# Whole 32-bit operands for attention scores and weighted values, and a later first join, in a fused attention and expert kernel

## The edit

Queries, keys, values and transposed probabilities are no longer kept as high and low parts but once, as float32. The scores of a block are one float32 product instead of a float32r product with 192 columns and one with 96, and need one slot of PSUM instead of two; VectorE scales and masks them in one operation instead of two. The weighted values of a pair of query blocks are one float32 product of 256 columns instead of three float32r ones. The subtractions on VectorE for these four operands go, and ScalarE's copy releases TensorE directly. The values are stored and loaded once instead of in two parts. In the first pass, ScalarE joins the first expert tile's planes after the copy of the first transposed probabilities in step 1, not ahead of step 1. The projections, the experts and the output projection stay as they were.

```diff
-        kT_both = sb("kT", [P, 2, NB, KCOLS], f32r)
-        kT = kT_both[:, 0, :, :], kT_both[:, 1, :, :]
-
-        v_both = sb("v", [P, NB, 2, TB, 2, HD], f32r)
-        v = v_both[:, :, 0, :, :, :], v_both[:, :, 1, :, :, :]
-        qT = pair("qT", [P, NB, NQ, HG, QB])
+        kT = sb("kT", [P, NB, KCOLS])
+
+        v = sb("v", [P, NB, TB, 2, HD])
+        qT = sb("qT", [P, NB, NQ, HG, QB])
         w_v = w_e, w_o
-        v_new = [h[:, 1, :, :, :].rearrange("p j h q -> p (j h q)").rearrange("p (s n) -> p s n", s=VS) for h in qT]
+        v_new = qT[:, 1, :, :, :].rearrange("p j h q -> p (j h q)").rearrange("p (s n) -> p s n", s=VS)
...
-        pT = pair("pT", [P, 2, HG, W])
+        pT = sb("pT", [P, 2, HG, W])
...
-        p_main, p_small = p_scores[:, :, 0, 0:KW], p_scores[:, :, 1, 0:KW]
+        p_tiles = p_scores[:, :, 0, 0:KW]
...
-                for part in range(2):
-                    sp.dma_start(v_rows[part, t * P:(t + 1) * P, h * 512:(h + 1) * 512],
-                                 F(v_new[part])[:, n % VS, :]).then_inc(v_kept[n % VS], 16)
+                sp.dma_start(v_rows[t * P:(t + 1) * P, h * 512:(h + 1) * 512], v_new[:, n % VS, :]).then_inc(v_kept[n % VS], 16)
...
-                rows = v_rows[:, b * NTOK:(b + 1) * NTOK, bass.ds(g * HD, HD)].rearrange("h (c p) d -> p h c d", p=P)
-                dst = F(v_both)[:, b, :, :, :, :]
-                for h in range(2):
-                    sp.dma_start(dst[:, h, :, 1, :], rows[:, h, :, :]).then_inc(v_in[b], 16)
-                    sp.dma_start(dst[W:P, h, :, 0, :], rows[0:W, h, :, :]).then_inc(v_in[b], 16)
-                    for c in arriving[:len(arriving) * h]:
-                        sp.wait_ge(xg_in[c], g * (16 * XG_BUF.count(c)) + 16)
-                    sp.dma_start(dst[0:W, h, 1:TB, 0, :], rows[W:P, h, 0:TB - 1, :]).then_inc(v_in[b], 16)
+                rows = v_rows[b * NTOK:(b + 1) * NTOK, bass.ds(g * HD, HD)].rearrange("(c p) d -> p c d", p=P)
+                dst = v[:, b, :, :, :]
+                sp.dma_start(dst[:, :, 1, :], rows).then_inc(v_in[b], 16)
+                sp.dma_start(dst[W:P, :, 0, :], rows[0:W, :, :]).then_inc(v_in[b], 16)
+                for c in arriving:
+                    sp.wait_ge(xg_in[c], g * (16 * XG_BUF.count(c)) + 16)
+                sp.dma_start(dst[0:W, 1:TB, 0, :], rows[W:P, 0:TB - 1, :]).then_inc(v_in[b], 16)
...
-                    nc.scalar.copy(kT[0][:, b, W:KCOLS], src[:, :]).then_inc(item_hi, 1)
+                    nc.scalar.copy(kT[:, b, W:KCOLS], src[:, :]).then_inc(item_out, 1)
                 else:
-                    nc.scalar.copy(qT[0][:, b, :, n, :],
-                                   src[:, :].rearrange("p (j q) -> p j q", j=NQ)).then_inc(item_hi, 1)
-
-            def v_hi_half(n):
+                    nc.scalar.copy(qT[:, b, :, n, :],
+                                   src[:, :].rearrange("p (j q) -> p j q", j=NQ)).then_inc(item_out, 1)
+
+            def v_half(n):
 
                 act.wait_ge(v_mm, n + 1)
                 if n >= VS:
-                    act.wait_ge(v_kept[n % VS], 32 * (n // VS))
-                nc.scalar.copy(v_new[0][:, n % VS, :], p_item[n % 2][:, :]).then_inc(v_hi, 1)
+                    act.wait_ge(v_kept[n % VS], 16 * (n // VS))
+                nc.scalar.copy(v_new[:, n % VS, :], p_item[n % 2][:, :]).then_inc(v_out, 1)
...
-            def a_step(g, s, last):
+            def a_step(g, s, last, joining=False):
                 mine = items_in(s, last)
                 ahead = int(s in OUT_AHEAD)
                 for half, i in mine[:ahead]:
                     item(g, half, i)
                 if 1 <= s <= T:
                     act.wait_ge(pt_mm, unit(g, s))
-                    nc.scalar.copy(pT[0][:, :, :, :].rearrange("p j h q -> p (j h q)"),
-                                   p_pt[:, :]).then_inc(pt_hi, 1)
+                    nc.scalar.copy(pT[:, :, :, :].rearrange("p j h q -> p (j h q)"), p_pt[:, :]).then_inc(pt_out, 1)
+                if joining:
+                    rows_joined(g, 0, last)
+                    rows_hi(g, 0)
...
-            rows_joined(0, 0, False)
-            rows_hi(0, 0)
+            a_step(0, 1, False, True)
             with act.Fori(0, G - 1) as g:
-                for s in range(1, STEPS):
+                for s in range(2, STEPS):
                     a_step(g, s, False)
-                a_step(g + 1, 0, False)
-            for s in range(1, STEPS):
+                for s in range(2):
+                    a_step(g + 1, s, False)
+            for s in range(2, STEPS):
                 a_step(G - 1, s, True)
...
-            def item(g, half, i):
-                kind, n = ITEM[i]
-                b = half % 2
-                src = p_item[(half * NI + i) % 2]
-                dve.wait_ge(item_hi, nth(g, half, i) + 1)
-                if kind == "k":
-                    nc.vector.tensor_tensor(kT[1][:, b, W:KCOLS], src[:, :], F(kT[0])[:, b, W:KCOLS],
-                                            ALU.subtract).then_inc(item_out, 1)
-                else:
-                    nc.vector.tensor_tensor(qT[1][:, b, :, n, :], src[:, :].rearrange("p (j q) -> p j q", j=NQ),
-                                            F(qT[0])[:, b, :, n, :], ALU.subtract).then_inc(item_out, 1)
-
-            def v_lo_half(n):
-
-                dve.wait_ge(v_hi, n + 1)
-                nc.vector.tensor_tensor(v_new[1][:, n % VS, :], p_item[n % 2][:, :], F(v_new[0])[:, n % VS, :],
-                                        ALU.subtract).then_inc(v_out, 1)
...
-                            nc.vector.scalar_tensor_tensor(scores[:, 0:2, :], p_small[:, 0:2, :], SCALE, mask[:, 0:2, :],
+                            nc.vector.scalar_tensor_tensor(scores[:, 0:2, :], p_tiles[:, 0:2, :], SCALE, mask[:, 0:2, :],
                                                            ALU.mult, ALU.add)
-                            nc.vector.scalar_tensor_tensor(scores[:, 2:4, :], p_small[:, 2:4, :], SCALE,
+                            nc.vector.scalar_tensor_tensor(scores[:, 2:4, :], p_tiles[:, 2:4, :], SCALE,
                                                            mask[:, 2:3, :].to_broadcast([P, 2, KW]),
-                                                           ALU.mult, ALU.add).then_inc(s_masked, 1)
+                                                           ALU.mult, ALU.add).then_inc(s_read, 1)
...
-                            nc.vector.scalar_tensor_tensor(scores, p_small, SCALE, mask[:, 2:3, :].to_broadcast([P, 4, KW]),
-                                                           ALU.mult, ALU.add).then_inc(s_masked, 1)
-                        dve.wait_ge(s_masked, unit(g, s + 1))
-                        nc.vector.scalar_tensor_tensor(scores, p_main, SCALE, scores, ALU.mult, ALU.add
-                                                       ).then_inc(s_read, 1)
+                            nc.vector.scalar_tensor_tensor(scores, p_tiles, SCALE, mask[:, 2:3, :].to_broadcast([P, 4, KW]),
+                                                           ALU.mult, ALU.add).then_inc(s_read, 1)
                         if light(s - 1, last):
                             heads_lo(g, s - 1)
                         dve.wait_ge(s_read, unit(g, s + 1))
...
-                    if 1 <= s <= T:
-                        dve.wait_ge(pt_hi, unit(g, s))
-                        nc.vector.tensor_tensor(pT[1][:, :, :, :].rearrange("p j h q -> p (j h q)"), p_pt[:, :],
-                                                F(pT[0])[:, :, :, :].rearrange("p j h q -> p (j h q)"),
-                                                ALU.subtract).then_inc(pt_lo, 1)
...
-                pe.wait_ge(pt_lo, unit(g, u + 1))
+                pe.wait_ge(pt_out, unit(g, u + 1))
                 pe.wait_ge(o_lo, unit(g, u))
                 if t == 0:
-                    pe.wait_ge(v_in[b], 96 * (g + 1))
+                    pe.wait_ge(v_in[b], 48 * (g + 1))
                 for jj in range(2):
-                    ins = product(p_o[:, jj * 256:(jj + 1) * 256],
-                                  [(cut(v, A, b, t, jj, A), cut(pT, A, jj, A, A))])
+                    ins = nc.tensor.matmul(p_o[:, jj * 256:(jj + 1) * 256], v[:, b, t, jj, :], pT[:, jj, :, :], start=True, stop=True)
...
-                            q_hi, q_lo = cut(qT, A, b, 4 * t + c, A, A)
                             keys = slice(j * W + i * QB, j * W + i * QB + KW)
-                            nc.tensor.matmul(p_scores[:, c, :, 0:KW], q_hi, kT_both[:, :, b, keys],
-                                             start=True, stop=False, skip_group_check=True)
-                            ins = nc.tensor.matmul(p_scores[:, c, 1, 0:KW], q_lo, kT[0][:, b, keys],
-                                                   start=False, stop=True, skip_group_check=True)
+                            ins = nc.tensor.matmul(p_scores[:, c, 0, 0:KW], qT[:, b, 4 * t + c, :, :], kT[:, b, keys],
```

(79 more changed lines are left out.)

## What the kernel has to compute

```
x: (2, 512, 512) float32;  xn = layernorm(x)
q = xn @ wq.T  (32 heads of 128);  k, v = xn @ wk.T, xn @ wv.T  (8 heads of 128)
s = q k^T / sqrt(128), for each query only the 64 keys up to itself
p = softmax(s);  o = p v;  attn = o @ wo.T
ffn: logits = xn @ W_gate + b_gate; the best 2 of 8 experts for each token;
     y = mean over the two of relu(xn @ W_e + b_e)
out = x + attn + ffn        (everything float32)
```

## The kernel as it stood

| | before |
|---|---|
| median of 3 runs | 666.15 us |
| profiled execution, its time | 667.78 us |
| its span in the profile | 666.0 us |
| TensorE (PE) busy | 655.6 us, 98% |
| weight loads (PEld) busy | 560.4 us, 84% |
| VectorE (DVE) busy | 395.1 us, 59% |
| ScalarE (ACT) busy | 387.6 us, 58% |
| GpSimd (POOL) busy | 301.4 us, 45% |
| granted TensorE clock, mean | 0.995 |
| chain that ended last | PE 84%, DVE 6%, ACT 5%, issue 3% |

### One profiled run, no edit

How to read it: one execution, slowest core, us unless ns; L and a number is a source line. 1 busy time by engine, 2 the same in 40 slices (tenths; PEclk the granted TensorE clock), 3 DMA queues, 4 the chain that set the end, 5 groups by cost and what they waited for, 6 DMA issues and landing times.

```text
span 666.0 us, 11320 instructions
## 1 busy us (share of the span) xinstructions
PE 655.6 (98%) x3516; PEld 560.4 (84%) x3516; DVE 395.1 (59%) x772; ACT 387.6 (58%) x974; POOL 301.4 (45%) x281
## 2 busy tenths in 40 slices
PE   8999989999999999999999999999999999999997
PEld 8888878888888888888888888888888888888886
DVE  6746355653776467653766467644776367644685
ACT  4562277734785357834784358735883468635743
POOL 3172164620774256720763255721763265622625
PEclk9999989999999999999999999999999999999999
DMA  8766955516483358526492458516691558516525
GB/s 294 284 254 260 268 151 150 157 30 199 132 230 68 88 177 214 146 33 213 136 218 51 101 197 211 128 31 201 156 211 39 126 185 205 122 31 202 112 67 203
DMA packets 89154, 104.60 MB, mean 157 GB/s; under 512 B 30128, under 2 KB 60848, under 8 KB 89136
## 3 DMA queue, kind: packets, MB, share of 16 engines
q1 hardware_dynamic: 83360, 89.96, 45.1%
q0 software_dynamic: 5776, 14.42, 11.2%
HBM read 77.09 MB, written 21.23 MB: 148 GB/s over the span
## 4 chain that ended last, share of the span: by engine, by line
PE 84%; DVE 6%; ACT 5%; issue 3%; DMA 1%; SPq 0%; ACTq 0%; DVEq 0%
PE p_item L1103 23%; PE p_out L1241 17%; PE p_y L1103 10%; PE p_out L1247 9%; PE p_o L1103 7%; PE p_item L1148 5%; PE p_scores L1287 5%; PE p_pt L1300 4%; PE p_scores L1289 2%; ACT w_e_hi L617 2%; DMA stage<-in_wkv 1%; DVE ring L1041 1%; ACT ring L743 1%; ACT qT_hi L627 1%; DVE nmax L1046 1%
## 5 line engine op out<-in xcount | busy, mean ns | idle before, releaser
L482 POOL TENSOR_TENSOR w_e_lo<-stage,w_e_hi 128x1024 fp32r<-128x1024 f32 x46 | 114.3, 2603 | 134.0 <-ACT w_e_hi L617 133.9
L743 ACT ACTIVATE ring<-ring,nmax 128x96 f32<-128x96 f32 x256 | 92.9, 365 | 52.5 <-DVE nmax L1046 52.2
L1103 PE MATMUL p_item<-xT_hi,w_q_hi 128*128 128x512 f32 x256 | 103.6, 405 | 0.0
L1103 PE MATMUL p_item<-xT_hi,w_q_lo 128*128 128x512 f32 x256 | 100.0, 391 | 0.0
L1103 PE MATMUL p_item<-xT_lo,w_q_hi 128*128 128x512 f32 x256 | 100.0, 390 | 0.0
L1241 PE MATMUL p_out<-w_o_hi,oT_hi 128*128 128x512 f32 x252 | 99.2, 394 | 0.0
L1241 PE MATMUL p_out<-w_o_lo,oT_hi 128*128 128x512 f32 x252 | 98.2, 390 | 0.0
L814 DVE TENSOR_TENSOR qT_lo<-p_item,qT_hi 128x512 fp32r<-128x512 f32 x64 | 44.2, 691 | 72.1 <-ACT qT_hi L627 72.1
L488 POOL TENSOR_TENSOR carry<-iota_e 128x1 f32<-128x1 f32 x69 | 17.6, 255 | 139.0 <-ACT y L766 116.6
L997 DVE TENSOR_TENSOR acc<-p_out,acc 128x512 f32<-128x512 f32 x63 | 43.2, 686 | 49.0 <-PE p_out L1247 49.0
L1247 PE MATMUL p_out<-w_o_hi,oT_lo 128*128 128x512 f32 x252 | 67.5, 389 | 0.0
(11 more groups left out here) (185 smaller groups left out, 1524.1 us busy)
## 6 DMA issues: line engine op xcount, KB each, us to landing
stage<-in_we SPq DMA_DIRECT2D x46, 512.0 KB, 4.6
stage<-in_wq SPq DMA_DIRECT2D x16, 512.0 KB, 5.4
v<-v_rows SPq DMA_DIRECT2D x32, 256.0 KB, 3.2
stage<-in_wo SPq DMA_DIRECT2D x16, 512.0 KB, 7.1
be_b<-in_be SPq DMA_DIRECT2D x23, 256.0 KB, 3.8
v_rows<-qT_hi SPq DMA_DIRECT2D x16, 256.0 KB, 2.1
v_rows<-qT_lo SPq DMA_DIRECT2D x16, 256.0 KB, 2.8
v<-v_rows SPq DMA_DIRECT2D x32, 128.0 KB, 3.1
```

Source lines behind the costliest of these rows:

```text
L482: nc.gpsimd.tensor_tensor(lo_ap, staged(name), F(hi_ap), ALU.subtract).then_inc(w_split, 1)
L743: e = nc.scalar.activation(pr[:, s % 2, c, :], pr[:, s % 2, c, :], ACT.Exp, bias=nmax[:, s % 2, c:c + 1], scale=1.0, accum_out=rsum[:, s % ...
L1103: ins = nc.tensor.matmul(out_ap, a, b, start=(n == 1), stop=(n == 3 * len(terms)))
```

## Timing with the edit

The kernel needs nearly the same time, 0.3% more.

The changed kernel took 668.71 us (median of 17 runs, 667.98 to 669.39) against 666.87 us for the kernel before in the same comparison (17 runs, 665.24 to 668.56). The ratio is 1.003, with a 95% interval of 1.0021 to 1.0039: 1.8 us slower.

The account below looks back on a forecast made before the run. TensorE was taken to bound the kernel, busy 73.84 of 74.00 us in a pass. The terms, 666 + 10.5 + 0.5 - 4 - 1 - 1, gave 671 us; the forecast was 670 us, range 661 to 677.

Parts of the forecast that it names:

- The weighted values: Attention's value products on TensorE: two 32-bit products replace six per unit, +0.17 us each, about +10.5 us over 64 units.
- The scores: Score products on TensorE: again eight instructions per unit, 0.83 to 0.88 us against 0.83, about +0.5 us in all.
- The first pass: TensorE's 2.91 us wait for transposed probabilities and the slow clock after it: 4 of roughly 6 us lost come back.
- The later passes: Steady passes of the loop: waits of TensorE that end return at most 0.2 us each, about 1 us.
- The tail: End of the kernel: one subtraction and one score pass less on VectorE give back about 1 us.
- The rival that did not happen: 32-bit products at 0.12 us per 256 columns: 0.47 us a unit, kernel near 645 us; faster by over 0.3%: chance 0.2.

## Review

### Why the prediction was right in direction and sized twice too large

The prediction said 670 us, about 4 us slower than before; the change made the kernel 1.8 us slower (ratio 1.003, 1.0021 to 1.0039), inside the range of 661 to 677 us. A unit below is 128 tokens of one pass; there are 8 units in each of 8 passes.

**The main cause.** The weighted values, made of two 32-bit products per unit instead of six float32r ones, occupy TensorE 0.86 us instead of 0.71, and TensorE is the engine that everything else waits for. With the values and probabilities alone put back in two parts, the changed kernel's later passes went from 74.92 to 73.80 us: 1.12 us for 8 units, 0.14 us each, 9.0 us over 64 units (the first and the last pass, where there are waits too, differed by 0.95 and 0.75 us). That kernel ran at 0.9918 of the time before, against 1.003 for the whole change, 7.5 us less. The rest of the change gave back about 8 of these 9 us. In the spans, at 1.12 us a pass: 9.0 added, less 1.0 in the prologue, 4.5 in the first pass, 2.3 in the six later ones and 0.6 in the last, is 0.6 us, as 666.0 and 666.6 us say. (Each give-back is the shorter stage, plus the 1.12 us of its own 8 units.)

**The weighted values (predicted +10.5 us): right, a little large.** I took 0.22 us for an instruction with 256 columns, twice what a 32-bit transpose of 128 columns takes, and so 0.17 us a unit; over 64 units that is 10.9 us, and I wrote 10.5. An instruction took 0.215 us, four of them 0.86, and the six products that they replace 0.71, so that a unit cost 0.14 to 0.15 us more. The Trainium skill, "FP8 and Floating Point Precision", section "TensorE Precision Notes", says that a true FP32 product makes four passes through the array. The trace comes near that at 256 columns: one 32-bit product takes 0.43 us, 3.6 times the 0.12 of a float32r one. Against three float32r products (0.36 us) the one 32-bit product is therefore the slower.

**The scores (predicted +0.5 us): small, as predicted, but with the other sign.** There are eight instructions before and eight after, 0.83 against 0.86 us for them, and the transposes behind them give the 0.03 us back. With the scores alone put back in two products, a later pass took 75.10 instead of 74.92 us, so the 32-bit scores save 0.18 us a pass, about 1.4 us in all; the products that follow the transposes then took 2.85 instead of 2.82 us in most steps, and why the mixed order of products costs that is not settled. The 96 columns of an instruction don't set its time: it takes 0.11 us, as much as one with 8 columns in the prologue (16 instructions in 1.75 us). The Trainium skill, "TensorE: Matmul & The Clock Gate", section "LDWEIGHTS (loading the stationary operand)", gives a weight load as its columns divided by 1.2 in ns, 107 ns at 128 columns. The 0.86 us for eight (0.108 each) agrees; that the loads are what sets the time is not shown by a run.

**The first pass (predicted -4 us): right size, and half wrong reason.** Before, TensorE stood 2.91 us for the transposed probabilities. From 94.86 to 101.30 us, behind that wait, its granted clock was 0.50 (1.2 GHz, the lower of its two levels), and a product recorded with 0.28 us elsewhere took 0.57. Cleared of its own 1.12 us, the first pass got 4.5 us shorter, and its clock stayed at 1.00. I put that down to the join, which moved behind ScalarE's copy of the probabilities. VectorE in the kernel before shows that its queue mattered too:

```profile
91.80 0.69 DVE L814 TENSOR_TENSOR qT_lo<-p_item,qT_hi 128x512 fp32r<-128x512 f32 x1 [3.42 <-ACT qT_hi L627]
...
94.05 0.68 DVE L1053 TENSOR_TENSOR pT_lo<-p_pt,pT_hi 128x512 fp32r<-128x512 f32 x1
```

TensorE waited for a low part that VectorE subtracted only at 94.05 us, 1.8 us after ScalarE's copy was done, behind a query's low part, two passes over the scores and a maximum; and that queue had itself stood 3.42 us for a copy that ScalarE made behind the join. Either edit alone removes the wait, or nearly so. With only the join moved, the kernel before took 0.9952 of its time, its first pass 75.55 instead of 79.96 us, and the wait was 0.24 us. With the join put back in the changed kernel, no wait for the probabilities came back: TensorE needs no low part there, and the copy was also done 0.9 us sooner in the pass (9.96 instead of 10.89 us after its first score product), half a microsecond before TensorE got to it. How much each of these two gave was not measured apart.

With the 32-bit operands in place, the moved join only made later copies late. The copy of the output weights began at 91.42 instead of 89.80 us, and TensorE's first output projection waited 0.89 instead of 0.21 us; the next unit's probabilities came later too, and cost a wait of 0.26 us that the other kernel has not. So the changed kernel is about 1.3 us faster without the moved join (ratio 1.0011 against 1.003). The prediction allowed for a wait for the output weights, but not for the join being better left where it was.

**The later passes (predicted at most 0.2 us each, 1 us in all): too small.** With the values' term (1.5 us too high) and the prologue (1.0 us, not in the sum) this is most of the miss. I read the return from the busy time of TensorE, 73.84 of 74.00 us. But the wait cost more than the idle time beside it, 0.16 us: behind it the six products started 0.31 us later than without it, since they did not overlap with the product ahead of them, and then took 0.81 us instead of 0.71. With only the scores in 32 bits, and so one subtraction and one score pass less in VectorE's queue, the wait was gone and a pass took 73.80 instead of 74.18 us. That is 0.38 us, more than twice the idle time, in every later pass, 2.3 us in all.

**The prologue (not in the sum).** Without the values' low parts TensorE reached the first scores of the first pass at 80.39, 79.95 and 79.92 us in three kernels; with them at 81.37, 82.27 and 81.10 us in three others. The spread among kernels of one kind is up to 1.2 us, so the size, about 1.5 us, is rough. **The tail (predicted -1 us)** gave 0.6.

**The rival that did not happen.** I gave one chance in five to a faster kernel, if 32-bit instructions passed their columns at the rate of the float32r ones, 0.12 us per 256. They took 0.215 us.

### What to carry to other kernels

Where TensorE is busy 98% of the time, count its instructions start to start, and treat what the other engines save as worth only the waits that it ends (each somewhat more than the idle time that the profile shows for it): here 134 us less of VectorE's work bought some 8 us, and 0.14 us more per unit on TensorE ate it. Price each part of a joint change alone: the 32-bit scores with the moved join made this kernel 0.8% faster (the moved join alone 0.5%), the 32-bit values turned that into 0.3% slower. When two edits remove one wait, keep the cheaper one, and look at what the other has pushed back. The 32-bit scores with the join left in its place, and values in two parts, were not run.

### What the hardware showed that I had not expected

A 32-bit product is two instructions, and their time has a floor and a slope: 0.11 us each at 8 and at 96 columns, 0.215 at 256. So at 96 columns it is no dearer than the two float32r products that it replaces (0.86 against 0.83 us for the four of a unit, and the 0.03 us came back behind them), and at 256 columns it is dearer than three. A wait for which the profile shows 0.16 us of idle TensorE cost 0.38 us a pass (0.41 us at its place), for the overlap lost around it. And a wait of 2.91 us was followed by at least 6.4 us at half the granted clock, while waits of 0.24 and 0.9 us in the first pass of the kernel with only the join moved left it at 1.00.
